# FFN up product for two node tiles per weight block, in four parts around the second bucket

**Profile.** The page is one execution under the profiler, slowest core; times in us unless marked ns, Lnnn a source line. Parts: engine busy times, 40 slices in busy tenths (PEclk is TensorE's granted clock), DMA queues, the critical chain, the costliest instruction groups (busy, mean ns, idle before and its releaser), DMA issues.

```text
span 2453.8 us, 30428 instructions
## 1 busy us (share of the span) xinstructions
PE 1708.6 (70%) x9109; PEld 1433.0 (58%) x9109; DVE 1249.9 (51%) x3123; ACT 899.9 (37%) x2592; POOL 1368.3 (56%) x1351
## 2 busy tenths in 40 slices
PE   4788884998844347775776776777677577577672
PEld 3566774887733236665665665666566466566552
DVE  8899995998870133333333333333333333333336
ACT  2567773787651012222222222222222222222223
POOL 3277785787776565555555555455455455555600
PEclk9899996999976668887887888888788788788886
DMA  2121101111100422222222222222222222222203
GB/s 87 51 55 38 49 14 36 38 55 55 38 5 5 147 86 69 72 75 78 69 71 84 69 69 78 65 76 73 65 73 75 66 76 74 75 69 71 84 9 105
DMA packets 95767, 156.58 MB, mean 64 GB/s; under 512 B 31996, under 2 KB 66318, under 8 KB 95596
## 3 DMA queue, kind: packets, MB, share of 16 engines
q0 software_dynamic: 55232, 113.59, 16.5%
q1 hardware_dynamic: 40364, 40.89, 5.3%
HBM read 139.76 MB, written 14.64 MB: 63 GB/s over the span
## 4 chain that ended last, share of the span: by engine, by line
PE 47%; issue 23%; POOL 10%; ACT 8%; DVE 7%; another core or an unknown queue 4%; DMA 1%; SPq 0%; DVEq 0%; ACTq 0%; POOLq 0%
PE bank L1514 45%; POOL sorted_records L638 10%; PE bank L1803 1%; ACT arena L1297 1%; ACT base L1297 1%; ACT side L1297 1%; ACT arena L1429 1%; ACT arena L1433 1%; ACT side L1505 1%; DVE arena L798 1%; ACT arena L1301 1%; DVE arena L723 0%; ACT base L1342 0%; DMA arena<-sorted_records 0%
## 5 line engine op out<-in xcount | busy, mean ns | idle before, releaser
L1514 PE MATMUL bank<-arena 128*128 128x128 f32 (+3 forms) x6320 | 1282.5, 358 | 471.1 <-issue 392.1
L1514 PEld LDWEIGHTS bank<-arena 128*128 128x128 f32 (+1 forms) x6320 | 1085.6, 203 | 647.2 <-issue 481.4
L655 POOL DMA_INDIRECT arena<-xn_rows,arena x852 | 824.9, 968 | 721.2 <-SPq L554 456.7
L638 POOL DMA_INDIRECT sorted_records<-arena x448 | 520.7, 1162 | 241.3 <-issue 145.5
L1161 DVE CUSTOM_DVE_ANT_0 arena<-arena 128x256 f32<-128x256 f32 x98 | 37.8, 423 | 455.9 <-ACT arena L1438 443.3
L1116 DVE TENSOR_TENSOR arena<-arena 128x640 f32<-128x640 bf16 (+1 forms) x204 | 164.1, 804 | 43.6 <-DVE arena L1110 17.2
L1110 DVE SCALAR_TENSOR_TENSOR arena<-io,arena 128x320 bf16<-128x320 f32 (+1 forms) x204 | 97.7, 479 | 124.2 <-issue 59.0
L1166 DVE SCALAR_TENSOR_TENSOR att_prod<-sg,att_neg 128x9 f32<-128x9 f32 x49 | 8.4, 170 | 299.1 <-issue 262.6
L1476 ACT ACTIVATE arena<-bank 128x256 f32<-128x256 f32 x49 | 18.8, 384 | 335.4 <-remote 244.8
L1514 PE MATMUL bank<-arena,base 128*128 128x128 f32 (+3 forms) x766 | 120.2, 290 | 25.4 <-ACT base L1301 16.5
L1514 PEld LDWEIGHTS bank<-arena,base 128*128 128x128 f32 (+2 forms) x766 | 112.5, 215 | 26.9 <-ACT base L1301 17.1
(11 more groups left out here) (309 smaller groups left out, 1926.3 us busy)
## 6 DMA issues: line engine op xcount, KB each, us to landing
arena<-xn_rows,arena POOLq DMA_INDIRECT x852
arena<-in_x SPq DMA_DIRECT2D x24, 512.0 KB
sorted_records<-arena POOLq DMA_INDIRECT x448
xn_rows<-arena SPq DMA_DIRECT2D x12, 512.0 KB
arena<-xn_rows SPq DMA_DIRECT2D x12, 512.0 KB
out<-base SPq DMA_DIRECT2D x4, 1024.0 KB
arena<-in_L_ffn_w SPq DMA_DIRECT2D x2, 1024.0 KB
arena<-sorted_records SPq DMA_DIRECT2D x6, 256.0 KB, 6.8
```

The source lines that it names most:

```text
L638: pool.indirect_dma_start(rec_dram, bass.IndirectOffsetOnAxis(ap=idx[0:PR, par, u:u + 1], axis=0), stage_rec[0:PR, par, u * 8:(u + 1) * 8] ...
L655: pool.indirect_dma_start(gring[:, c % GR, :], None, xn_dram, bass.IndirectOffsetOnAxis(ap=rring[:, c, 3:4].bitcast(I32), axis=0)).then_in ...
L1514: return pe.matmul(out_, lhsT, rhs, start=start, stop=stop, **kw)
```

**Timings so far.**

| what | value |
|---|---|
| median of 3 runs | 2457.8 us (2457.78 to 2458.11) |
| profiled execution: its time, its span | 2455.53 us, 2453.8 us |
| TensorE products busy | 1708.6 us (70%) |
| TensorE weight loads busy | 1433.0 us (58%) |
| VectorE / ScalarE / GpSimd busy | 1249.9 / 899.9 / 1368.3 us |
| chain that ended last | PE 47%, issue 23%, POOL 10%, ACT 8%, DVE 7% |
| granted TensorE clock, 1000 to 1500 us | 0.83 |

**Task.**

```python
# graph: two weighted segment sums over the edges, then products, attention, residual
output_low  = relu(segment_sum(val_low [:, None] * (x @ weight_low )[col], row))
output_high = relu(segment_sum(val_high[:, None] * (x @ weight_high)[col], row))
x = x + gnn(xn, ...) + mix(xn, ...)
# feed-forward on the layer norm of x
weights = xn2 @ wr + br                       # one score per node
_, idx = top_k(weights, k)                    # half of the nodes, less one
h = gelu(sel @ w1 + b1)                       # 256 -> 1024: the up product
y = (h @ w2 + b2) * w_sel                     # 1024 -> 256: the down product
x = x + (processed_by_scatter(y) + xn2)
```

**Modification.** Tiles are taken in pairs (0,1), (2,3), ... The turned features of both stand side by side in `x2t`, so each block of up weights is loaded for 256 columns in place of 128. The pair's up product is cut into four parts of two hidden blocks each: in an odd stage i parts 0 and 1 of the pair (i-3, i-2) are done ahead of the second bucket and parts 2 and 3 behind it. They reuse banks 4 and 5, so parts 2 and 3 wait for the Gelus of parts 0 and 1. The Gelus act on 256 columns at a time; those of parts 2 and 3 stand in the next stage. Both down products of a pair are done in the even stage after it, into two halves of bank 7, and both are scaled there. The last tile (T is odd) is done alone, in the end. Some tiles in SBUF are moved to make room.

```diff
-        x2t = r2.take([P, KD, P])
+        x2t = r2.take([P, KD, 2, P])
+        fh_mid = r2.take([P, 2, 2, P])
...
-        fh = r2.take([P, KF, P])
+        fh = [fh_mid] + [r2.take([P, 2, 2, P]) for _ in range(KF // 2 - 1)]
...
-            def gelu(i, part):
-                act.wait_ge(S("f1_psum"), 2 * i + part + 1)
-                for f in range(part * KF // 2, (part + 1) * KF // 2):
-                    act.activation(fh[:, f, :], bank[4 + part][:, (f % 4) * P:(f % 4 + 1) * P], ACT.Gelu_apprx_tanh,
+            def gelu_pair(j, part):
+                act.wait_ge(S("f1_psum"), 4 * j + part + 1)
+                for q in range(2):
+                    act.activation(fh[part][:, q, :, :].rearrange("p u n -> p (u n)"), bank[4 + part % 2][:, q * 2 * P:(q + 1) * 2 * P],
+                                   ACT.Gelu_apprx_tanh, bias=b1f[:, 2 * part + q:2 * part + q + 1]).then_inc(S("fh_ready"), 1)
+            def gelu_last(half):
+                act.wait_ge(S("f1_psum"), 2 * (T - 1) + half + 1)
+                for f in range(half * KF // 2, (half + 1) * KF // 2):
+                    act.activation(fh[f // 2][:, f % 2, 0, :], bank[4 + half][:, (f % 4) * P:(f % 4 + 1) * P], ACT.Gelu_apprx_tanh,
                                    bias=b1f[:, f:f + 1]).then_inc(S("fh_ready"), 1)
             def sums(i):
...
             def copy_x2t(a):
                 act.wait_ge(S("xt_psum"), a + 1)
-                act.activation(x2t[:, :, :].rearrange("p k n -> p (k n)"), bank[6][:, 0:D], ACT.Copy).then_inc(S("x2t_ready"), 1)
+                act.activation(x2t[:, :, a % 2, :], bank[6][:, 0:D].rearrange("p (k n) -> p k n", k=KD), ACT.Copy).then_inc(S("x2t_ready"), 1)
             def attention(i):
                 act.wait_ge(S("lg_ready"), i)
...
                     y = o
             def scale_y(a):
-                act.wait_ge(S("y_psum"), a + 1)
+                act.wait_ge(S("y_psum"), min(a - a % 2 + 2, T))
                 act.wait_ge(S("w_ready"), a + 1)
-                act.activation(side[:, ds(a * D, D)], bank[7][:, 0:D], ACT.Copy, scale=wall[:, ds(a, 1)]).then_inc(S("y_ready"), 1)
+                act.activation(side[:, ds(a * D, D)], bank[7][:, (a % 2) * D:(a % 2 + 1) * D], ACT.Copy, scale=wall[:, ds(a, 1)]).then_inc(S("y_ready"), 1)
             def stage(i, here, before1, before2, before3):
                 if before1:
                     sums(i)
                 if before2:
                     copy_x2t(i - 2)
+                if i % 2 == 0 and i >= 4:
+                    gelu_pair(i // 2 - 2, 2)
+                    gelu_pair(i // 2 - 2, 3)
                 if here:
                     act.wait_ge(S("sel_used"), 4 * i + 2)
                     act.activation(agg[:, 0, :], bank[0][:, 0:D], ACT.Copy).then_inc(S("agg_a"), 1)
...
                     attention(i)
                 if not here:
-                    scale_y(i - 3)
-                    gelu(i - 2, 0)
+                    gelu_pair(i // 2 - 1, 0)
+                    gelu_pair(i // 2 - 1, 1)
                     newton(i)
-                    gelu(i - 2, 1)
+                    gelu_pair(i // 2 - 1, 2)
+                    gelu_pair(i // 2 - 1, 3)
                     return
                 if before1:
                     newton(i)
-                if before3:
+                if i % 2 == 0 and i >= 4:
+                    scale_y(i - 4)
                     scale_y(i - 3)
-                if before2:
-                    gelu(i - 2, 0)
-                    gelu(i - 2, 1)
+                if i % 2 == 1 and i >= 3:
+                    gelu_pair(i // 2 - 1, 0)
+                    gelu_pair(i // 2 - 1, 1)
             def end():
                 copy_x2t(T - 1)
+                scale_y(T - 3)
                 scale_y(T - 2)
-                gelu(T - 1, 0)
-                gelu(T - 1, 1)
+                gelu_last(0)
+                gelu_last(1)
                 scale_y(T - 1)
                 act.wait_ge(S("mask_ready"), 1)
                 act.wait_ge(S("y_ready"), T)
...
                     ins = add_col(acc, msel[:, (2 * b + 1) % NBUF, j, :], rest + VIS + j, False, j == VIS - 1)
                 ins.then_inc(S("sel_used"), 1)
-            def up(part):
-                for f in range(part * KF // 2, (part + 1) * KF // 2):
+            def up_pair(j, part):
+                if part > 1:
+                    pe.wait_ge(S("fh_ready"), KF * j + 2 * part - 2)
+                for q in range(2):
+                    f = 2 * part + q
                     for k in range(KD):
-                        ins = mm(bank[4 + part][:, (f % 4) * P:(f % 4 + 1) * P], w1f[:, k, f * P:(f + 1) * P], x2t[:, k, :],
+                        ins = mm(bank[4 + part % 2][:, q * 2 * P:(q + 1) * 2 * P], w1f[:, k, f * P:(f + 1) * P],
+                                 x2t[:, k, :, :].rearrange("p u n -> p (u n)"), k == 0, k == KD - 1)
+                ins.then_inc(S("f1_psum"), 1)
+            def up_last(half):
+                for f in range(half * KF // 2, (half + 1) * KF // 2):
+                    for k in range(KD):
+                        ins = mm(bank[4 + half][:, (f % 4) * P:(f % 4 + 1) * P], w1f[:, k, f * P:(f + 1) * P], x2t[:, k, 0, :],
                                  k == 0, k == KD - 1)
                 return ins
-            def down(lo, hi):
+            def down_bias(u):
+                mm(bank[7][:, u * D:(u + 1) * D], ones_b[0:65, :], b2f3[0:65, :], True, False, skip_group_check=True)
+            def down(u, lo, hi):
                 for f in range(lo, hi):
-                    ins = mm(bank[7][:, 0:D], fh[:, f, :], w2f[:, f, :], False, f == KF - 1)
+                    ins = mm(bank[7][:, u * D:(u + 1) * D], fh[f // 2][:, f % 2, u, :], w2f[:, f, :], False, f == KF - 1,
+                             skip_group_check=True)
                 return ins
+            def down_pair(a):
+                pe.wait_ge(S("fh_ready"), KF * (a // 2 + 1))
+                wait(pe, S("y_ready"), a)
+                for u in range(2):
+                    down_bias(u)
+                    down(u, 0, KF).then_inc(S("y_psum"), 1)
             def stage(i, here, before1, before2, before3):
                 if before1:
...
                         for h in range(2):
                             ins = pe.transpose(bank[2][:, k * D + h * P:k * D + (h + 1) * P], agg[:, h, k * P:(k + 1) * P], ident[:, :])
                     ins.then_inc(S("at_psum"), 1)
-                if before3:
-                    wait(pe, S("y_ready"), i - 3)
-                    mm(bank[7][:, 0:D], ones_b[0:65, :], b2f3[0:65, :], True, False)
-                    pe.wait_ge(S("fh_ready"), (i - 2) * KF)
                 if before2:
                     pe.wait_ge(S("x2_ready"), i - 1)
+                    wait(pe, S("x2t_ready"), i - 2)
                     for k in range(KD):
                         ins = pe.transpose(bank[6][:, k * P:(k + 1) * P], x2n[:, k * P:(k + 1) * P], ident[:, :])
                     ins.then_inc(S("xt_psum"), 1)
...
                 if here:
                     wait(pe, S("agg_a"), i)
                     bucket(2 * i, bank[0])
-                if before3:
-                    down(0, KF).then_inc(S("y_psum"), 1)
-                if before2:
-                    if isinstance(i, int) and i == 2:
+                if i % 2 == 0 and i >= 4:
+                    down_pair(i - 4)
+                if i % 2 == 1 and i >= 3:
+                    if i == 3:
                         pe.wait_ge(S("ffn_loaded"), 16 * 2)
                     pe.wait_ge(S("x2t_ready"), i - 1)
-                    for part in range(2):
-                        up(part).then_inc(S("f1_psum"), 1)
+                    up_pair(i // 2 - 1, 0)
+                    up_pair(i // 2 - 1, 1)
                 if here:
                     wait(pe, S("agg_b"), i)
                     bucket(2 * i + 1, bank[1])
+                if i % 2 == 1 and i >= 3:
+                    up_pair(i // 2 - 1, 2)
+                    up_pair(i // 2 - 1, 3)
             pe.sem_inc(S("sel_x_used"), 1)
...
                 pe.wait_ge(S("cnt_ready"), r + 1)
                 mm(bank[0][:, 0:15], ones_f[:, :], cnt[:, :], True, True).then_inc(S("cnt_total"), 1)
-            def down_bias(a):
-                wait(pe, S("y_ready"), a)
-                mm(bank[7][:, 0:D], ones_b[0:65, :], b2f3[0:65, :], True, False)
             def end():
-                down_bias(T - 2)
+                down_pair(T - 3)
                 pe.wait_ge(S("x2_ready"), T)
+                pe.wait_ge(S("x2t_ready"), T - 1)
                 for k in range(KD):
                     ins = pe.transpose(bank[6][:, k * P:(k + 1) * P], x2n[:, k * P:(k + 1) * P], ident[:, :])
                 ins.then_inc(S("xt_psum"), 1)
-                pe.wait_ge(S("fh_ready"), (T - 1) * KF)
-                down(0, KF).then_inc(S("y_psum"), 1)
                 count_total(0)
                 pe.wait_ge(S("x2t_ready"), T)
-                up(0).then_inc(S("f1_psum"), 1)
```

(32 more changed lines are left out.)

**Predicted.** The prediction took TensorE, short of instructions, to set the pace in the bucket stages. Denser products (13 us), work during ScalarE's copy (10) and smaller issue gaps (25) sum to 48 us, giving 2410 us, range 2345 to 2454.

**After the run.** New time over old: 0.9345, so faster.

The kernel with the change takes 2295.7 us (median of 10 runs, 2283.8 to 2307.5) against 2456.9 us before: a ratio of 0.9345, 95% interval 0.9316 to 0.9374, or 161 us less. The prediction was 2410 us with a range of 2345 to 2454 us, so the change gained over three times what was forecast and the time lies outside the range. The profiled execution has a span of 2269.0 us (2453.8 us before).

What follows compares the result with a forecast made beforehand.

Steps and rivals of the forecast that it cites:

- issue gaps: TensorE idle marked "issue" before 128x128 products in bucket stages: 323.8 us, about 7.7 us each, read as lacking instructions.
- Half the up instructions: Up product's 64 loads and products per tile become 32, shrinking the gaps: about 60 us over 48 stages, 25 counted.
- denser products: Up product of a pair: 8 wide instructions take 1.89 us, 16 narrow ones 2.03; about 13 us over 24 pairs.
- ScalarE's copy: Behind the second bucket, TensorE works while ScalarE copies the second sum out, a 0.47 us wait: some 10 us.
- the sum: Predicted total gain of the whole change over the kernel before: 48 us.
- The slower outcome that was named: Third up part waits for first part's Gelus, 1 to 2 us in 24 stages: about 2475 us; slower 0.12.
- the tail: Kernel's end: one more down product, where TensorE waited 3.05 us; nothing counted.

**Why the prediction was wrong.**

The main cause of the gain lies on GpSimd's side, and the prediction never looked there. Some 10 to 13 us into a burst of row gathers (9.7 to 13.3 us in 41 of the 42 bursts of the old kernel's stages) TensorE's instructions begin to come singly, and they do so until the burst's last transfers end. GpSimd in turn can start the next burst only when TensorE has summed a second bucket and given its ring columns back. Before the change the second bucket was the last work of a stage: TensorE was held up in the up product until the burst of gathers had ended, then did the second bucket, and only then could the next burst begin, so the two took turns. With the change half of the up product stands behind the second bucket, columns come free earlier, and the next gathers run beside it. In the same 42 stages TensorE's idle time fell from 382 to 271 us, and the stretch from 1313 to 1144 us.

Three runs show the cause in the old kernel. Without the gathers after the first 32 columns it took 1970.4 us in place of 2476.9 us, so the gathers are what holds TensorE up. Moving half of the up product behind the second bucket, with the Gelus that belong to it, took it from 2473.8 to 2370.9 us. The same move with the columns given back as late as before took 2496.6 us, a ratio of 1.009 (1.007 to 1.012), so the move pays by the early return of the columns. For the pairs of the change itself a late return was not run; that the same holds there is inferred.

Point by point:

- **TensorE sets the pace and its issue gaps mean that it is short of instructions.** The gaps were the right place, the reading was wrong. With the gathers cut out after the first 32 columns the gaps vanished and the granted clock of the 42 stages was 1.00, with every TensorE instruction still there. The page counts 85 packets, 1.39 MB in all, on one of the two queues that carry instructions (q8), with and without the gathers. The gathers did not slow these packets down either: in the 42 stages one took 1.04 us on average with them and 1.09 us without. The Trainium skill, "Runtime: NRT & Kernel Launch", section "Instruction fetch mechanics", says that an engine's sequencer fetches its program in blocks of 256 instructions while it runs the current one; the trace agrees, in that the same stream of blocks held nothing up once the gathers were gone.
- **Half the up instructions, a sixth of a stage's, shrink the gaps: 60 us possible, 25 us counted.** Direction right, size too small. The old kernel with half as many up products, each of 256 columns, and the old order took 2399 us against 2477 us: 78 us (73 to 109 us by its four runs), of which denser products were counted as 13 us. Why fewer instructions help by that much is not settled; without the gathers there would be no such gap to shrink.
- **Two parts of the up product behind the second bucket fill the time of ScalarE's copy: 10 us.** This is the term that failed most. The step was right that work behind the second bucket pays, but its reason was the 0.47 us of a copy, 11 us over 24 stages. The new order with narrow products, as many instructions as before, took 2349.6 us, a ratio of 0.946 to the old kernel or about 130 us, and moving half of the old up product behind the second bucket gave 103 us. The copy cannot give that. The earlier return of the columns can: with it undone, all of the 103 us were lost.
- **What the change costs was not in the sum at all.** With the gathers left out of both, the changed kernel is 116 us slower than the old one, 2086 against 1970 us (its other run took 2122 us). TensorE reaches the second bucket of an odd stage before VectorE has made its selection, and waits 117.0 us over 42 stages where it waited 44.4 us; with the gathers the wait for VectorE rose from 4.7 to 91.4 us. How much of that the gathers hide, as TensorE would have been held up anyway, is not shown.
- **The slower outcome that was named, a wait of the third part of the up product for the Gelus of the first.** It hardly occurred: 5.5 us in all of 42 stages, two times.
- **Nothing counted for the tail, the work behind the last bucket.** Right: 78.2 us before, 79.7 us after, from the last copy of a second bucket to the end.
- **The clock was left out.** The granted clock of the 42 stages rose from 0.83 to 0.88 as TensorE's idle time fell; in one stage of the old kernel it was 1.00 while TensorE ran without a gap, and 0.71 in the 8.7 us in which it was held up. What the rise gave of the 161 us was not measured by itself. The Trainium skill, "TensorE: Matmul & The Clock Gate", section "Part 1: The HAM clock gate (the "warmup" mystery)", says that idleness throttles the array to half rate and activity releases it; the trace agrees, with a mean of 0.83 with the gaps and 1.00, that is 2.4 GHz, with the gathers and the gaps gone.

What stays open is what in the gathers holds TensorE up, and why only 10 to 13 us after a burst begins. It isn't their bytes: with 64 bytes per row in place of 1024 the kernel took 2496 us, a ratio of 1.009 (1.004 to 1.015). The Trainium skill, "NOTIFIC — the notification-queue block", section "3. Interfaces", says that a full internal FIFO of that block can stall an engine; no run here shows whether that takes part.

**What to carry to other kernels.**

Where one engine fills a ring that another empties, ask of a reordering not only what the consumer waits for, but when it gives ring space back: work that needs no ring space belongs behind the step that frees it. A wait of the producer for space (here 410.3 us that GpSimd waits for ring columns) says where to look, even when the producer looks half idle, but not what caused it: here it shrank with every gain, to 308.1 us also when only the up products were made wide. To tell, put the release of the space back alone. When products with no visible releaser come one at a time, cut out the transfers beside them before blaming the instruction stream.

**What the runs showed of the hardware that was not expected.**

Gathers hold TensorE up, and not by their bytes: the same 42 stages took 1313 us with 1 KB rows, 1344 us with as many rows of 64 bytes and 876 us without gathers. The hold does not begin with the burst: in 41 of the 42 bursts of the old kernel TensorE's first gap came 9.7 to 13.3 us after the first packet, and the last gap ended at most 2.5 us after the last packet.

While TensorE is held up, its completions come late as well. In one stage of the kernel before, ScalarE's scaling of the down product waits for the last of that product. The timeline of all engines, kernel before:

```profile
1598.07 0.21 DVE L1203 TENSOR_SCALAR wall<-nr,br 128x1 f32<-128x1 f32 x1
...
1603.26 0.47 ACT L1467 ACTIVATE side<-bank,wall 128x256 f32<-128x256 f32 x1 [6.98 <-remote]
```

ScalarE starts it at 1603.26 us, after 6.98 us of a wait with no visible releaser; the score it also needs had been written long before (the newer tile's by 1598.3 us). The product records down to that one are the first 44 of the 65 that the trace puts between 1581.5 and 1593.6 us. So when products stop with "issue" ahead of them, the start times of those just before are no proof that they were complete.

And the order that is 161 us faster with gathers is 116 us slower without them: the worth of a schedule on one engine turned over with the traffic of another.
